# Attention and mixture-of-experts kernel: the first group of broadcast routing weights read as two steps of two pairs, each with its own semaphore

### What does this kernel compute?

```python
aff = sigmoid(x @ Wr + br)
top_v, top_i = top_k(aff, 8)
w_full[token, top_i] = top_v / (sum(top_v) + 1e-9)
gate = silu(einsum('th,ehi->eti', x, Wg) + bg)
up = einsum('th,ehi->eti', x, Wu) + bu
down = einsum('eti,eih->eth', gate * up, Wd) + bd
routed = einsum('te,eth->th', w_full, down)
out = x1 + gb * (shared + routed)
```

### What was edited?

The first of the four groups (pairs 0 to 3, buffer `kT_hl`) is read with four DMAs in place of two: first pairs 0 and 1 for both halves of the partitions, which signal a new semaphore `spread_first`, then pairs 2 and 3 for both halves, which signal `spread_in[0]`. DVE waits for the first before pair 0 and for the second before pair 2. The other three groups are read as before, behind these. The bytes are the same.

```diff
         spread_in = [sem(f"spread_in{j}") for j in range(PAIRS // GROUP)]
+        spread_first = sem("spread_first")
...
-                    for c in range(2):
-                        rows = halves[c:c + 1, GROUP * j:GROUP * (j + 1), :].broadcast_to([INNER, GROUP, HALF])
-                        sp.dma_start(spread[j][INNER * c:INNER * (c + 1), :, :], rows).then_inc(spread_in[j], 16)
+                    for first, last in ((0, 2), (2, GROUP)) if j == 0 else ((0, GROUP),):
+                        landed = spread_first if (j, first) == (0, 0) else spread_in[j]
+                        for c in range(2):
+                            rows = halves[c:c + 1, GROUP * j + first:GROUP * j + last, :]
+                            sp.dma_start(spread[j][INNER * c:INNER * (c + 1), first:last, :],
+                                         rows.broadcast_to([INNER, last - first, HALF])).then_inc(landed, 16)
...
             def weigh_gate(t, p, r):
 
                 j = p // GROUP
-                if p % GROUP == 0:
+                if p == 0:
+                    dve.wait_ge(spread_first, 32 * (t + 1))
+                elif p == 2 or (p > 0 and p % GROUP == 0):
                     dve.wait_ge(spread_in[j], 32 * (t + 1))
```

### What does the profiler show before the change?

One profiled execution on the slowest core, in us unless ns is written; L12 is line 12 of the kernel. 1 busy time (PEld: TensorE's weight loads), 2 busy tenths in 40 slices (PEclk: granted clock), 3 DMA queues, 4 the chain that ended last, 5 costly groups with the idle time before them and its releaser, 6 DMA issues.

```text
span 1035.5 us, 20942 instructions
## 1 busy us (share of the span) xinstructions
PE 998.1 (96%) x5428; PEld 837.6 (81%) x5428; DVE 784.5 (76%) x2025; ACT 642.6 (62%) x1338; POOL 561.1 (54%) x634
## 2 busy tenths in 40 slices
PE   5999999999999999999999999997999999999998
PEld 4788888888888888888888888885777777777786
DVE  5777778677877777777868778775978778787764
ACT  2666666466666556666746666655766566667664
POOL 4655553555555455555445555532866566566565
PEclk9999999999999999999999999999999999999999
DMA  8100000000000000000000000004384483582580
GB/s 256 42 0 0 0 0 1 1 0 0 0 0 0 0 0 0 0 0 0 0 0 2 0 0 0 0 1 101 68 173 87 90 175 70 105 175 61 116 176 10
DMA packets 30534, 44.30 MB, mean 43 GB/s; under 512 B 3200, under 2 KB 13088, under 8 KB 30112
## 3 DMA queue, kind: packets, MB, share of 16 engines
q1 hardware_dynamic: 30496, 43.86, 18.8%
HBM read 41.23 MB, written 2.62 MB: 42 GB/s over the span
## 4 chain that ended last, share of the span: by engine, by line
PE 78%; DVE 6%; DMA 5%; ACT 4%; issue 4%; POOL 2%; SPq 0%; DVEq 0%; POOLq 0%; ACTq 0%
PE mixed L377 24%; PE turned L1332 12%; PE scores L1319 8%; PE scores L377 8%; PE scores L1324 6%; PE project L377 6%; PE scores L1320 6%; PE turned L377 6%; DMA kT_hl<-w_rows 4%; DVE probs L978 1%; DVE probs L991 1%; POOL pT_hl L591 1%; ACT scores L1225 1%; ACT pT_hl L1203 1%; DMA w_rows<-wq 1%
## 5 line engine op out<-in xcount | busy, mean ns | idle before, releaser
L492 POOL TENSOR_SCALAR probs<-probs,rtotal 128x512 f32<-128x512 f32 (+7 forms) x256 | 190.5, 748 | 180.7 <-DVE rtotal L665 179.1
L1089 ACT ACTIVATE pT_hl<-turned 128x512 fp32r<-128x512 f32 (+3 forms) x384 | 186.0, 485 | 157.2 <-PE turned L1332 157.2
L377 PE MATMUL mixed<-pT_hl,v_hl 128*128 128x512 f32 (+3 forms) x1152 | 271.4, 363 | 0.2
L591 POOL TENSOR_TENSOR pT_hl<-probs,pT_hl 128x512 fp32r<-128x512 f32 x136 | 176.3, 1300 | 117.0 <-ACT pT_hl L1203 116.6
L671 DVE TENSOR_TENSOR pT_hl<-turned,pT_hl 128x512 fp32r<-128x512 f32 (+3 forms) x384 | 210.9, 552 | 32.7 <-ACT pT_hl L1089 30.0
L377 PEld LDWEIGHTS mixed<-pT_hl,v_hl 128*128 128x128 f32 x1152 | 185.3, 190 | 22.3 <-DVE pT_hl L671 1.8
L1332 PE MATMUL turned<-eye,probs 128*128 128x128 f32 x1152 | 183.9, 273 | 0.7 <-DVE pT_hl L671 0.7
L1081 ACT ACTIVATE probs<-probs,nmax 128x512 f32<-128x512 f32 (+6 forms) x224 | 160.1, 716 | 29.8 <-DVE nmax L660 29.8
L660 DVE CUSTOM_DVE_ANT_0 probs<-scores,mask_row 128x512 f32<-128x512 f32 (+6 forms) x224 | 152.7, 684 | 32.4 <-PE scores L1324 31.9
L1332 PEld LDWEIGHTS turned<-eye,probs 128*128 128x128 f32 x1152 | 142.1, 141 | 36.4 <-DVE pT_hl L671 6.8
L1319 PE MATMUL scores<-kT_hl,qT_hl 128*128 128x512 f32 (+5 forms) x384 | 145.7, 381 | 5.7 <-issue 3.9
(11 more groups left out here) (147 smaller groups left out, 1355.4 us busy)
## 6 DMA issues: line engine op xcount, KB each, us to landing
kT_hl<-w_rows SPq DMA_DIRECT2D x16, 512.0 KB, 6.0
qT_hl<-w_rows SPq DMA_DIRECT2D x16, 512.0 KB, 10.0
wo_hl<-w_rows SPq DMA_DIRECT2D x16, 512.0 KB, 13.3
arena<-w_rows SPq DMA_DIRECT2D x16, 512.0 KB, 16.4
out_dram<-x SPq DMA_DIRECT2D x8, 256.0 KB, 5.9
x<-in_L_attn_x_dram SPq DMA_DIRECT2D x3, 512.0 KB, 7.2
w<-in_L_ffn_Wg_dram SPq DMA_DIRECT2D x1, 1024.0 KB, 6.8
w<-in_L_ffn_Wu_dram SPq DMA_DIRECT2D x1, 1024.0 KB, 7.4
```

What stands on the lines that cost most here:

```text
L377: mm = pe.matmul(to, left[a], right[c], start=first and n == 0, stop=last and n == 2)
L492: pool.tensor_scalar(probs[:, at], probs[:, at], rtotal[:, i:i + 1], 1.0, ALU.mult, ALU.mult)\
L591: pool.tensor_tensor(act_hl[:, LO, z, :], hf[:, r, :], f32(act_hl[:, HI, z, :]), ALU.subtract)\
L1089: act.activation(pT_hl[:, HI, s % RING, at], turned[s % 2][:, at], ACT.Copy).then_inc(p_high, 1)
```

### What were the times without the change?

| what | before |
|---|---|
| median of 3 runs | 1036.4 us (1036.38 to 1036.68) |
| the profiled execution's own time | 1037.3 us |
| its span in the profile | 1035.5 us |
| mean granted TensorE clock | 0.997 |
| PE busy | 998.1 us, 96% of the span |
| DVE busy | 784.5 us, 76% |
| ACT busy | 642.6 us, 62% |
| POOL busy | 561.1 us, 54% |
| chain that ended last | PE 78%, DVE 6%, DMA 5%, ACT 4%, issue 4%, POOL 2% |
| of it, DMA `kT_hl<-w_rows` | 4% |

### What did the forecast say?

PE was taken to bound the expert part; 1.7 and perhaps 0.3 us at the first tile plus 1.5 us at later tiles, together 3.5 us off 1036.4, gave 1032.9 us, 8 times in 10 between 1030.4 and 1035.6.

### What happened to the run time?

New time over old: 0.9961, so close to no change.

| what | before | after |
|---|---|---|
| median of 12 runs each, taken together | 1036.85 us (1036.14 to 1039.89) | 1033.47 us (1032.65 to 1034.95) |
| ratio, 95% interval | | 0.9961 (0.9954 to 0.9969) |
| span in the profile | 1035.5 us | 1031.1 us |
| mean granted TensorE clock | 0.997 | 0.996 |
| PE busy | 998.1 us | 997.2 us |

The kernel became 0.39% faster by this ratio, about 4.0 us; the quotient of the two medians is 0.9967, or 3.4 us. PE does the same work; it stands less. The lines of the changed kernel have other numbers: L447 of before is L450, L377 is L378, L978 is L984 and L991 is L997.

What follows compares the result with a forecast made beforehand.

Steps and rivals of the forecast that it cites:

- Landing of the first step: First tile: the first two new DMAs, 512 KB together, land near 716.8 us, freeing pair 0 about 3.2 us earlier.
- Landing of the second step: First tile: pairs 2 and 3 land near 720.2 us, like the whole group before; little of DVE's wait returns.
- the way to a slower kernel: Later waits take back PE's gain, 0.3 us lost at each of eight tiles: 1038.8 us; slower by over 0.2%: 0.04.
- The first tile: First expert tile: up of unit 2 starts at 719.97 instead of 721.64, 1.7 us; the next up gives perhaps 0.3.
- The later tiles: Tiles behind the first: DVE's 10.7 us of waits all go; of PE's waits there, 1.5 us counted as gain.

### Why was the prediction right?

**The main cause.** DVE held pair 0, the first product of each tile with a routing weight, until all four pairs of the group had landed, and behind DVE's late products PE stood, at the first tile before the up matmul of unit 2. The early release of pairs 0 and 1 took this away: DVE's waits for the group fell from 15.5 us in seven waits to none. With the same four DMAs but one wait for all of them, 13.1 us of waits were left and the kernel took 1035.89 us against 1036.95 of the kernel before; with the second wait the ratio is 0.9961, 1033.47 against 1036.85 us. By the ratios (0.9990 and 0.9961) the separate wait gives about 3 of the 4 us, and the smaller DMAs by themselves about 1 us, with an interval that ends just short of nothing (0.9980 to 0.9999). The forecast had counted nothing for the smaller DMAs.

**Landing of the first step.** The forecast was that the first two DMAs, 512 KB together, land about 5.1 us after the first issue, as the first 512 KB did before. The second of them was issued 0.68 us after the first and landed 4.4 us later, so 5.0 us. Pair 0 then waited no longer for it but for SiLU: it started 5.56 us after the first issue, against 8.28 before, 2.7 us earlier and not 3.2.

**Landing of the second step, and the way to a slower kernel.** Pairs 2 and 3 were forecast to land near 8.5 us after the first issue, with little wait. They landed after 7.7 us (the fourth DMA, issued at 713.17 us, took 5.75 us), and pair 2 was multiplied at 720.97 us, 2 us after that. The way by which the kernel would have become slower was that the other groups, which start 1.3 us later, make DVE wait instead. No wait for the second step or for the second group stands in the trace, so that cost nothing here. The margin shrank all the same: the second group had landed at least 2.2 us before its first use in every tile before, and 0.4 us before it in the third tile with the change. The Trainium skill, in "Perfetto Trace Analysis", section "DMA Optimizations", says that splitting a DMA may let parts start sooner, and the whole complete sooner where the DMA engines are generally idle. Here they were not idle (a DMA share of 0.76 to 1.07 in the 6 us from the first gate matmul on, in the trace of before); the runs agree in direction, 9.0 against 9.4 us on average from the store of the rows until all of a group had landed, but most of the gain came only with a wait of its own for the first part.

**The first tile.** 1.7 us for the first up and 0.3 us for the next were forecast. The step from gate to up of unit 2 fell from 2.37 to 0.70 us, 1.67 us; the next up came 1.40 us behind the first, where it was 1.72, so 0.32 us; 0.12 us more came before the first down product. But 0.37 us went the other way: the first four matmul groups took 4.79 us, where they took 4.42, since PE's clock came back later. In all 9.32 us became 7.58, a gain of 1.74 us.

That this comes near the 2.0 us is in part luck. The forecast was read from one trace, in which the whole group landed late: 7.6 us after the issue of its second DMA. In two other traces whose first tile reads the whole group it was 6.9 us (the kernel with two steps in the later tiles only, and the one with four tiny DMAs behind the group). There the step from gate to up of unit 2 was 1.47 and 1.30 us and not 2.37, and 8.68 and 8.64 us lay between the first gate and the first down product. In the one with the tiny DMAs (gate and up of unit 2):

```profile
719.15 0.86 PE L379 MATMUL turned<-hT_hl,arena 128*128 128x512 f32 x3
720.45 0.97 PE L379 MATMUL scores<-hT_hl,arena 128*128 128x512 f32 x3 [0.44 <-DVE probs L998]
```

Against these the change gains about 1.1 us. With the two steps in the first tile alone the kernel was about 1.5 us faster, 0.3 to 2.7 us by the interval.

**The later tiles.** 1.5 us were forecast and the two traces show 2.09 us (305.75 to 303.66). Three traces that read the whole group in these tiles give 1.3 to 2.7 us against 303.66, 2.0 on average; with the two steps in the later tiles alone the kernel was about 1.9 us faster, 0.7 to 3.0 us by the interval. So the term was probably too small, but 1.5 us is not excluded. One thing that it left out is shown. It was read from PE's waits for DVE's product alone, at the starts of the tiles. DVE's delay is also handed on by other work in its fixed order: the transposes of the next tile's input wait for the normalised rows of DVE. Early in the third tile this wait of PE was 1.24 us before,

```profile
812.06 0.66 PE L1462 MATMUL project<-eye,yT 128*128 128x128 f32 x4 [1.24 <-DVE yT L888]
```

and 0.88 us with the change:

```profile
809.05 0.66 PE L1468 MATMUL project<-eye,yT 128*128 128x128 f32 x4 [0.88 <-DVE yT L892]
```

That is 0.36 us that the forecast did not count. This stretch took 40.03 us before and 39.15 after, from the first down product of the third tile to that of the fourth; but where the other kernels wait for the whole group it took 39.52 or 39.53 us in three traces, so 0.37 us come back in every trace and the rest of the 0.88 us was a late landing of the group (10.1 us after the store) in the trace of before. Over the expert part PE's waits for these rows fell from 4.2 to 3.5 us. With the change the tiles are also more even: in the two traces without a wait for the group in the later tiles, each of the seven stretches from one tile's first down product to the next agrees within 0.02 us, while the second of them took 39.94 to 40.84 us in the four kernels that wait for all of it, against 39.55 in those two.

**Why 15.5 us of waits were worth only 4 us.** In the changed kernel DVE waits for ACT's SiLU before the same products 19.8 us in 17 waits, where it was 10.6 in 8. So 9.2 of the 15.5 us came back as waits for the next releaser, who had been hidden behind the DMA, and of what remains a part was slack that PE never felt. The forecast counted PE's waits and not DVE's, and that is why its sum, 3.5 us, came near the 4.0 measured. Its two terms were probably off in opposite directions, 2.0 us for the first tile against about 1.5, and 1.5 for the later ones against about 1.9, so that the sum fits better than either. The two traces are 4.4 us apart; 0.52 us of that already stood between them at the first gate matmul (714.85 and 714.33 us), in work that the change does not touch.

### What carries over to other kernels?

Where a consumer takes a group of loads one by one, let it wait for the first piece by itself: a semaphore for all of the group makes the first user pay for the last byte. Price the gain from the waits of the engine that bounds the kernel, at every place where the delayed engine hands something on, and look up who releases the waiting instruction next; here SiLU took over after 2.7 of the 3.2 us that the earlier landing offered. Check that the rest of the group lands before its first use, which here had 2.0 us to spare in the tightest tile, and that what is loaded behind it still does, which here had 0.4 us. Before pricing a wait from one trace, look at how much it varies: the wait of the first tile was 4.8 us in one trace and 4.1 to 4.2 us in two others that read the same group whole.

### What did the runs show of the hardware?

**The clock at the start of the expert part.** PE stands about 3.0 us before the first gate matmul, and then runs for a while at the lower of its two levels, 1.2 GHz. The moment of return differs between executions. In the kernel before (window from:to, us, PE busy and matmuls, granted clock, DMA share, GB/s):

```profile
714.80:716.80 2.00, 1.96 (x5) 0.52 0.76 187
716.80:718.80 2.00, 2.00 (x8) 0.62 1.05 223
718.80:720.80 2.00, 1.33 (x6) 1.00 1.07 210
```

In the kernel with two steps in the first tile only, from its own first gate matmul at 715.40 us:

```profile
715.40:717.40 2.00, 2.00 (x5) 0.50 0.89 217
717.40:719.40 2.00, 2.00 (x7) 0.50 0.92 206
719.40:721.40 2.00, 2.00 (x7) 0.55 1.01 212
721.40:723.40 2.00, 2.00 (x10) 1.00 1.07 204
```

Worked out from these shares, the level of 2.4 GHz is back about 3.5 us after the first gate matmul in the first (0.62 is 24% of the second window at the upper level, so from about 718.3 us) and after nearly 6 us in the other (0.55 is 10% of the third, so from about 721.2 us). The same stretch up to gate of unit 2 took 4.42 us in the one and 5.25 us in the other, 0.83 us more; that is why this kernel's trace shows only 1.0 us of gain in its first tile (8.32 us against 9.32). The Trainium skill, "TensorE: Matmul & The Clock Gate", Part 1, "What's actually happening", says that the number of matmuls at the lower clock varies between runs of the same kernel; the traces of these nearly equal kernels agree. Over all six traces the stretch took 4.42, 4.68 and 4.80 us where the first tile's group is read whole, and 4.42, 4.79 and 5.25 us where it is read in four DMAs. The shortest is the same in both, so a shift by the change is not shown, but three traces of each are too few to exclude one.

**Broadcast reads of 256 KB against 512 KB.** The first DMA of a tile took 5.0 us at 512 KB (4.9 to 5.1 in the eight tiles before the change) and 3.5 to 4.0 us at 256 KB: half the bytes for 70 to 80% of the time. A part that does not depend on the size would make it so; as an estimate from 5.0 us and a mean of 3.8 us it is 2 x 3.8 - 5.0, so about 2.6 us, with other DMAs in the queues in both cases. A piece of it stands in the traces: at the first tile the first packet of the reads moves 1.4 us after the issue, at either size. The Trainium skill, "DMA: Bandwidth & Descriptors", section "Anatomy of one DMA — SWDGE (gpsimd) path", gives about 2.0 us as the fixed part of a DMA that GpSimd issues; SP issues them here, and the traces agree that such a part exists, not on its size.
